# Layers 2 and 3 of a graph network: one tile of every fourth batch fetched row by row by SyncE and ScalarE instead of GpSimd

## The edit

In layer 2 the last tile of every fourth batch is left out of GpSimd's gathers. SyncE fetches its 128 rows with 128 DMAs of one row each, 32 in each of four batches, whose source addresses come from registers that it loads from SBUF, 16 at a time. In rounds two and three ScalarE fetches the last but one tile of these batches in the same way. In layer 3 SyncE fetches the last tile of every fourth batch into a buffer of one tile, and VectorE adds that tile by an instruction of its own; the attributes get four buffers instead of two. GpSimd makes the row numbers for this as integers earlier (in layer 1). Semaphores are renamed or shared.

```diff
+EVERY = 4
+ONE_LOAD = 16
@@ stage_gcn, gpsimd
+            pool.wait_ge(S["slots_in0"].sem, S["slots_in0"].n + 128)
+            nc.gpsimd.tensor_copy(K["row_numbers"][0:QT, :, :], K["tile_ids"][0:QT, :, :, 3])
+            for h in range(2):
+                nc.gpsimd.tensor_scalar(K["dir_numbers"][0:QT, 4 * h:4 * h + 4, :], K["tile_ids"][0:QT, 4 * h:4 * h + 4, :, 0],
+                                        2.0, float(h), ALU.mult, ALU.add)
@@ stage_rgcn (layer 2)
+        def by_rows(l, g):
+
+            return (2 if l else 1) if g % EVERY == EVERY - 1 else 0
+
+        def ring_count(l, g):
+            return 16 * sum(BG - by_rows(k, i) for k in range(l + 1) for i in range(g % RING, 2 * gathers if k < l else g + 1, RING))
+
+        def load_rows(eng, t, quarter, single):
+
+            part = P // EVERY
+            numbers = K["row_numbers"][t % QT:t % QT + 1, t // QT, :]
+            for e0 in range(quarter * part, (quarter + 1) * part, ONE_LOAD):
+                at = some_offsets(eng, numbers, e0, ONE_LOAD, NW * P * R - 1)
+                for u in range(ONE_LOAD):
+                    eng.dma_start(rows[e0 + u:e0 + u + 1, t % SLOTS, :], table[ds(at[u], 1), :]).then_inc(single.sem, 16)
+
+        def runs_done(g):
+
+            h, k = g // gathers, g % gathers
+            return per_half * h + k - RING + 3 if k >= RING else min(gathers + k - RING + 3, per_half) if h else 0
+
@@ sync
+                for k in range(YR):
+                    sp.wait_ge(stored[k].sem, 16 * uses[k] * (l + 1))
+                single = S[f"single{l}"]
                 for g in range(2 * gathers):
-                    turns = l * (2 * gathers // RING) + g // RING + 1
-                    sp.wait_ge(ring[g % RING].sem, 16 * BG * turns)
+                    mine = g // EVERY * EVERY + EVERY - 1
+                    if g % EVERY == 0 and runs_done(mine):
+                        sp.wait_ge(S["summed"].sem, S["summed"].n + n * l + runs_done(mine))
+                    load_rows(sp, mine * BG + BG - 1, g % EVERY, single)
+                    sp.wait_ge(ring[g % RING].sem, ring_count(l, g))
+                    if g == mine:
+                        sp.wait_ge(single.sem, 16 * P * (g // EVERY + 1))
+                        if l:
+                            sp.wait_ge(S[f"single_act{l}"].sem, 16 * P * (g // EVERY + 1))
                     sp.sem_inc(S["landed"].sem, 1)
@@ scalar
+                for k in range(YR):
+                    act.wait_ge(stored[k].sem, 16 * uses[k] * (l + 1))
+                for g in range(EVERY - 1, 2 * gathers, EVERY):
+                    if runs_done(g):
+                        act.wait_ge(S["summed"].sem, S["summed"].n + n * l + runs_done(g))
+                    for quarter in range(EVERY):
+                        load_rows(act, g * BG + BG - 2, quarter, S[f"single_act{l}"])
+                    act.wait_ge(S[f"single_act{l}"].sem, 16 * P * (g // EVERY + 1))
@@ gpsimd
-                        for u in range(g * BG, (g + 1) * BG):
+                        for u in range(g * BG, (g + 1) * BG - by_rows(0 if isinstance(l, int) else 1, h * gathers + g)):
                             to, t = (h * HT + u) % SLOTS, h * HT + u
@@ stage_directional (layer 3), sync
+            def load_attr(b):
+                if b >= MRING:
+                    need(sp, S["attr_turned"], b - MRING + 1)
+                sp.dma_start(attr[:, b % MRING, :, :], attrs[:, b * BG:(b + 1) * BG, :]).then_inc(attr_in[b % MRING].sem, 16)
+
+            load_attr(0)
+            load_attr(1)
+            for b in range(2 * nt):
+                mine = b // MRING * MRING + MRING - 1
+                if b + 2 < 2 * nt:
+                    load_attr(b + 2)
+                if b % MRING == 0 and b:
+                    need(sp, S["c_made"], NG * b)
+                t, part = mine * BG + BG - 1, P // MRING
+                numbers = K["dir_numbers"][t % QT:t % QT + 1, t // QT, :]
+                for e0 in range(b % MRING * part, (b % MRING + 1) * part, ONE_LOAD):
+                    at = some_offsets(sp, numbers, e0, ONE_LOAD, 2 * NW * P - 1)
+                    for u in range(ONE_LOAD):
+                        sp.dma_start(single[e0 + u:e0 + u + 1, :], table[ds(at[u], 1), :]).then_inc(S["single3"].sem, 16)
@@ gpsimd
-                for u in range(BG):
+                for u in range(BG - (b % MRING == MRING - 1)):
@@ vector
+                    if r == MRING - 1:
+                        need(v, S["single3"], 16 * P * (i + 1), half * 16 * P * bodies)
...
+                        if own:
+                            made = nc.vector.tensor_tensor(msg[:, r, e - 1, :], bank[:, (e - 1 - s) * F:(e - s) * F],
+                                                           single[:, :], ALU.add)
```

More of the change, by code:

```diff
@@ L40 @@
 SLOTS = RING * BG
+EVERY = 4
+ONE_LOAD = 16
 GROUPS_T = [(0, 4), (4, 8), (8, 11), (11, 14)]
 assert HT % SLOTS == 0 and HT % (MRING * BG) == 0 and HT % 4 == 0 and HP % 4 == 0 and QP <= P
-assert HP - HT == 2 * BG and NW - 1 <= 2 * BG
+assert HP - HT == 2 * BG and NW - 1 <= 2 * BG and HT // BG % EVERY == 0
 PS_, LS = P, -(-E // P)
@@ L147 @@
     "ring6": "in its seventh",
+    "single0": "rows that SP loads one by one, layer 2's first round",
+    "single1": "second",
+    "single2": "third",
+    "single_act1": "rows that scalar loads one by one, layer 2's second round",
+    "single_act2": "third",
+    "single3": "rows of layer 3's table that SyncE loads one by one",
+    "slots_in2": "layer 3: attributes of batches 2, 6, ..",
+    "slots_in3": "of batches 3, 7, ..",
     "landed": "batches of rows that are there, in their order, layer 2",
     "runs_in": "edges of the tiles of layer 2 and 3's runs, a run to a partition",
[L150 to L153, removed]
     "attr_made": "a batch's attributes, masked and split",
@@ L190 @@
     "right_taken": "right half by vector",
-    "y_stored0": "the window's rows of the table are in DRAM, windows 0, 4, ..",
+    "y_stored0": "rows of layer 2's or 3's table are in DRAM, windows or turns 0, 4, ..",
     "y_stored1": "windows 1, 5, ..",
@@ L208 @@
     "t_taken": "copied out, with the constant",
[L209 to L212, removed]
     "base_made": "a bank of the nodes' own share of h Wu, in PSUM",
@@ L1815, in stage_nodes0 @@
     passed(S, bank_out=len(ACT_BANKS), bank_out_v=len(DVE_BANKS), bank_summed=nb, var_made=1, root_made=1, norm_ready=1,
-           normed=len(NORM_ACT), normed_v=len(NORM_DVE), x_turned=nb, x_back=nb, p_made=nb)
+           normed=len(NORM_ACT), normed_v=len(NORM_DVE), x_turned=nb, x_back=nb, p_made=nb, locs_turned=6, locs_back=6)
 def stage_gcn(nc, S, top, d, K):
@@ L1983, in turn_ids @@
                 if i:
-                    pe.wait_ge(S["ids_back"].sem, i)
+                    need(pe, S["locs_back"], i)
                 for k in range(4):
@@ L1987, in turn_ids @@
                                                K["ident"][0:n, 0:n])
-                last.then_inc(S["ids_turned"].sem, 1)
+                last.then_inc(S["locs_turned"].sem, 1)
             turn_ids(0)
@@ L2018, in ids_back @@
                 at = slice(h * HT, (h + 1) * HT)
-                act.wait_ge(S["ids_turned"].sem, i + 1)
+                need(act, S["locs_turned"], i + 1)
                 if kind < 2:
                     nc.scalar.activation(K[("loc1", "types")[kind]][:, h * HP:(h + 1) * HP], bank[:, 0:HP], ACT.Copy)\
-                        .then_inc(S["ids_back"].sem, 1)
+                        .then_inc(S["locs_back"].sem, 1)
                 elif kind == 2:
-                    nc.scalar.activation(K["rel_rows"][:, at], bank[:, 0:HT], ACT.Copy).then_inc(S["ids_back"].sem, 1)
+                    nc.scalar.activation(K["rel_rows"][:, at], bank[:, 0:HT], ACT.Copy).then_inc(S["locs_back"].sem, 1)
                 else:
                     nc.scalar.activation(K["dir_rows"][:, at], bank[:, 0:HT], ACT.Copy, scale=2.0, bias=float(h))\
-                        .then_inc(S["ids_back"].sem, 1)
+                        .then_inc(S["locs_back"].sem, 1)
             for i in ACT_BANKS:
@@ L2154, in _ @@
                     batches(act, n // 2, batch)
[L2155 to L2158, removed]
+                    continue
+                if l == L - 1:
+                    act.wait_ge(S["w2_turned"].sem, 1)
+                    nc.scalar.activation(w2T[:, :], bank[:, 0:2 * F], ACT.Copy).then_inc(S["w2_back"].sem, 1)
+                    act.wait_ge(S["fold_made"].sem, 1)
+                    nc.scalar.activation(K["W2Wu"][:, :], bank[:, 0:2 * F], ACT.Copy).then_inc(S["fold_back"].sem, 1)
+                for k in range(YR):
[6 more added lines that the diff above has]
+                    act.wait_ge(S[f"single_act{l}"].sem, 16 * P * (g // EVERY + 1))
         @block.gpsimd
@@ L2162, in _, with gather_round @@
             nc.gpsimd.memset(K["w1e_wide"][:, :, :, :], 0.0).then_inc(S["zeroed"].sem, 1)
-            with pool.Fori(0, L) as l:
+            def gather_round(l):
```

(47 more changed lines are left out.)

## The computation

```python
def rgcn_conv(x, src, dst, etype, W, root, bias):        # layer 2, called three times
    msg = x[src]
    seg = dst * r + etype
    sums = segment_sum(msg, seg, n * r)
    cnt = segment_sum(ones, seg, n * r)
    h = (sums / maximum(cnt, 1.0)[:, None]).reshape(n, r, -1)
    return einsum('nrf,rfo->no', h, W) + x @ root + bias

def directional_msg(x, src, dst, edge_attr, req, W1, b1, W2, b2, n_nodes):   # layer 3, once for each half of the edges
    m = concatenate([x[src], edge_attr, req_e], axis=-1)
    h = relu(m @ W1 + b1) @ W2 + b2
    return segment_sum(h, dst, n_nodes)

u = relu(rgcn_conv(x, ..., W1, root1, b1))
u = relu(rgcn_conv(u, ..., W2, root2, b2))
x = layernorm(x + rgcn_conv(u, ..., W3, root3, b3))
h = (1 + eps) * x + directional_msg(first half) + directional_msg(second half)
x = layernorm(x + relu(h @ Wu + bu))
```

## The kernel as it stood

| | |
|---|---|
| median of 3 runs | 7340.76 us (7340.02 to 7348.5) |
| profiled execution | 7337.76 us, span 7336.1 us |
| busy: TensorE, VectorE, ScalarE, GpSimd | 4026.5, 3627.3, 1016.1, 4612.3 us |
| gathers of layer 2: count, time from first to last start | 2352, from 3095.8 to 6204.0 us |
| gathers of layer 3 | 784, from 6247.7 to 7265.3 us |
| mean granted TensorE clock | 0.686 of full speed |

### One profiled run, no edit

How to read it: one execution, slowest core, us unless ns; L and a number is a source line. 1 busy time by engine, 2 the same in 40 slices (tenths; PEclk the granted TensorE clock), 3 DMA queues, 4 the chain that set the end, 5 groups by cost and what they waited for, 6 DMA issues and landing times. The chain is left out here.

```text
span 7336.1 us, 94949 instructions
## 1 busy us (share of the span) xinstructions
PE 4026.5 (55%) x24517; PEld 3505.3 (48%) x24525; DVE 3627.3 (49%) x8648; ACT 1016.1 (14%) x2015; POOL 4612.3 (63%) x4812
## 2 busy tenths in 40 slices
PE   1035764656658888877777833333633333555555
PEld 0023543555547777667666532323423333554554
DVE  8999886666668777434444322222322222332323
ACT  1000001222225433311111100000100000111111
POOL 3777776777760100177777477777477776777674
PEclk6555555666669999866666766666766666777778
DMA  2000002333346200222222322222322221322221
GB/s 72 10 2 2 2 4 73 105 108 107 105 113 233 75 0 0 81 52 52 52 52 52 103 52 52 52 52 52 106 52 52 52 52 44 72 58 56 55 57 45
DMA packets 422341, 443.28 MB, mean 60 GB/s; under 512 B 314460, under 2 KB 329910, under 8 KB 422002
## 3 DMA queue, kind: packets, MB, share of 16 engines
q0 software_dynamic: 152688, 264.85, 14.4%
q1 hardware_dynamic: 260614, 124.34, 6.3%
q10 hardware_dynamic: 8928, 52.83, 1.8%
HBM read 339.63 MB, written 108.40 MB: 61 GB/s over the span
## 5 line engine op out<-in xcount | busy, mean ns | idle before, releaser
L2178 POOL DMA_INDIRECT Y_rows<-scratch_Y,rel_rows x2352 | 2256.4, 959 | 902.7 <-issue 716.2
L2332 PE MATMUL acc<-Y_rows,onehot 128*128 x5040 | 977.5, 381 | 1412.6 <-SPq L2123 1301.0
L2332 PEld LDWEIGHTS acc<-Y_rows,onehot 128*128 128x128 f32 x5040 | 943.5, 292 | 1440.4 <-issue 1440.3
L2227 DVE TENSOR_SCALAR onehot<-col,loc,edge_weight 128x128 f32<-128x128 f32 x2520 | 667.9, 368 | 1485.4 <-PE acc L2332 1485.4
L2472 POOL DMA_INDIRECT T_rows<-scratch_T,dir_rows x784 | 755.6, 964 | 305.7 <-issue 246.9
L1395 POOL DMA_INDIRECT Q_rows<-scratch_Q,rows x806 | 764.5, 949 | 267.5 <-issue 222.6
L934 POOL DMA_INDIRECT scratch_rec<-scatter_recs,scatter_rows x782 | 773.2, 989 | 250.3 <-issue 231.4
L1547 PE MATMUL psum_h<-PN,onehotT 128*128 x1612 | 521.4, 464 | 409.3 <-ACT attr_termsT L1502 214.3
L1547 PEld LDWEIGHTS psum_h<-PN,onehotT 128*128 128x128 f32 x1612 | 423.1, 321 | 473.3 <-issue 436.3
L2581 PE MATMUL acc<-w1e_wide,attrT 112*128 112x128 f32 x1568 | 301.4, 349 | 361.8 <-DVE messages L2497 332.0
L2581 PEld LDWEIGHTS acc<-w1e_wide,attrT 112*128 112x128 f32 x1568 | 266.0, 254 | 387.8 <-DVE messages L2497 343.7
(11 more groups left out here) (484 smaller groups left out, 6615.2 us busy)
## 6 DMA issues: line engine op xcount, KB each, us to landing
scratch_c<-c_gamma ACTq DMA_DIRECT2D x62, 832.0 KB
c_in<-scratch_c SPq DMA_DIRECT2D x62, 832.0 KB, 4.4
scratch_Y<-Y_window SPq DMA_DIRECT2D x75, 512.0 KB, 2.6
Y_rows<-scratch_Y,rel_rows POOLq DMA_INDIRECT x2352, 2.5
slots<-scratch_rec SPq DMA_DIRECT2D x806, 2.0 KB
Q_rows<-scratch_Q,rows POOLq DMA_INDIRECT x806
T_rows<-scratch_T,dir_rows POOLq DMA_INDIRECT x784
scratch_rec<-scatter_recs,scatter_rows POOLq DMA_INDIRECT x782
```

The costliest lines, as they stand in the source:

```text
L2178: nc.gpsimd.indirect_dma_start(rows[:, to, :], None, table, bass.IndirectOffsetOnAxis(ap=K["rel_rows"][:, t:t + 1], axis=0))\
L2227: made = nc.vector.tensor_scalar(oh[:, h, u, :], K["col"][:, 0:P], loc[:, t], K["weight"][:, t], ALU.is_equal, ALU.mult)
L2332: added = nc.tensor.matmul(ps[:, ds(win[u], P)], oh[:, h, u, :], rows_f[:, ds(at[u], F)], start=False, stop=True, skip_group_check=True)
```

## Expected

GpSimd's gathers were taken to set the pace in layer 2's rounds and layer 3: 84 moved gathers x 1.27 = 106 us, less 10 us for landing, leaves 96, so 7341 - 96 = 7245 us, range 7222 to 7440.

## Timing with the edit

New time over old: 0.9921, so faster.

The changed kernel takes 7285.59 us (median of 4 runs, 7278.52 to 7293.13) against 7344.63 us for the one before in the same runs: ratio 0.9921, 95% interval 0.9907 to 0.9936. That is 59 us less, where 96 were forecast. The profiled execution has a span of 7276.8 us against 7336.1.

A forecast was written before the change was run, and what follows sets the result against it.

The forecast's parts named there:

- the sum: Layers 2 and 3: 84 gathers off GpSimd at 1.27 us give 106 us, less 10 us kept back, 96 us.
- 10 had been held back: Ends of four stages: 10 us kept back for the 2.5 us landing that the last single rows may show.
- A gather's period of 1.27 us, times the gathers moved, is the gain where gathers set the pace.: Layers 2 and 3: GpSimd's path shortens by 84 x 1.27 = 106 us.
- All three rounds of layer 2 are paced by gathers.: Layer 2: GpSimd's gathers set the pace; 14 moved in round one, 28 in each of rounds two and three.
- The waits quoted for the forecast: TensorE's waits for SyncE's signal of landed rows, 1140 us in the stretch read; layer 3's adds wait too.
- Layer 3's 14 gathers gain 18 us.: Layer 3: gathers set the pace, so the 14 moved off GpSimd shorten its path at 1.27 us each.
- the rival: Layers 2 and 3: SyncE sets the pace at 75 us a tile, 7565 us; slower had chance 0.30.
- A row costs SyncE 0.52 us, so 128 rows take 66 us, and the loads of row numbers are unknown.: SyncE's queue: 128 rows fit barely within 70 us of 55 gathers; eight row-number loads per tile have no profile row.
- The slower side of the forecast: Loads and landing make a tile 75 us; 56 groups lose 4 us each, 7565 us; slower had chance 0.30.

## Afterwards

### Why the forecast of faster held and its sum did not

The time fell from 7345 to 7286 us, 0.8%, inside the forecast range (7222 to 7440) and in the forecast direction, but by 59 us where 96 were forecast. **The main cause is the one forecast, in two of the four stages only: in layer 2's rounds two and three GpSimd's gathers set the pace, and taking 28 of them off GpSimd made each round 34 us shorter.** Around it stand one gain that was forecast and did not come, one that turned into a loss, and one that nobody forecast. That the total missed by no more than 37 us is in part luck, as errors cancel: by the table below the moved tiles gained 71 us less than the sum had for them, and 24 us came from elsewhere and 10 had been held back.

Three kernels take the total apart, each against the kernel before in the same runs and good to 8 to 12 us. With GpSimd's conversions alone (the three instructions that make the row numbers) the kernel before took 0.9973 of its time, 20 us less. With the change in layer 2 and the conversions, but layer 3 as before, it took 0.9876, so the moved tiles of layer 2 gain 71 us more, about what two rounds of 34 us give. With the whole change it took 0.9921, so layer 3's part gives 33 us back.

By stretch, from the profiled executions (span 7336.1 to 7276.8 us, -59.3), in us. A stretch begins at the first store of a round's table, the last at that of layer 3's. The trace with the conversions alone is from a later set of runs, in which the kernel before was 8 us faster, so the split is good to some us:

| stretch | all | conversions alone | rest: moved tiles | forecast for the tiles |
|---|---|---|---|---|
| ahead of layer 2 | +6.0 | +7.5 | -1.5 | 0 |
| layer 2, round one | -10.2 | -8.9 | -1.3 | -18 |
| round two | -42.2 | -7.8 | -34.4 | -35 |
| round three | -41.0 | -6.8 | -34.2 | -35 |
| layer 3 and output | +28.1 | -8.0 | +36.1 | -18 |
| sum | -59.3 | -24.0 | -35.3 | -106, less 10 held back |

1. *"A gather's period of 1.27 us, times the gathers moved, is the gain where gathers set the pace."* Right for rounds two and three: 28 times 1.27 us are 35.6 us, and 34.4 and 34.2 came. In the kernel before, TensorE waited 1277.8 of the 2118 us of these two rounds for SyncE's signal that rows have landed, and it works off a batch in about 5 us. The Trainium skill states, in "Trainium Kernel Development and Optimization", section "Key Constraints", that DMAs from SyncE, ScalarE and GpSimd run on the same 16 DMA engines, so that issuing from several engines saves only the issue time. This trace agrees on the saving: the gain is the time that GpSimd had spent on issuing the moved gathers, and the DMA share of these rounds hardly changes, 0.21 against 0.22.

2. *"All three rounds of layer 2 are paced by gathers."* This step failed for round one. There TensorE, ScalarE and VectorE also pick each edge's relation weight, a chain of 16.3 us a batch (VectorE's first step of it comes 60 times, from 3136.7 to 4098.4 us in the kernel before), and TensorE waited for landed rows only 23.2 us in the whole round of the kernel before. The waits quoted for the forecast were taken from 4400 us on, that is from rounds two and three and layer 3. With round one's gathers put back to GpSimd the round took 1057.6 us against 1056.2, and the kernel 7285.55 against 7285.59 us: the 14 gathers moved there gained 1.4 us of the 18 forecast, which cannot be told from nothing.

3. *"Layer 3's 14 gathers gain 18 us."* This step failed and cost most: the moved tiles made layer 3 36 us longer, and with layer 3 alone put back the kernel took 7247 us, 38 less than with it. The cause is the hand-over of the one buffer of the single tile. SyncE needs 66 us for 128 rows, which fits into a group of four batches; but it may not start the next tile until VectorE has added the last one, which happens only at the end of the fourth batch. And VectorE waits for the single rows ahead of that batch's first add, though only the last add reads them. So loading and adding take turns: in one group VectorE begins 1.1 us behind the last row, its adds take 8.4 us, and SyncE's next row follows 1.7 us later, 11 us in which SyncE fetches no rows. A group became 75.5 us on average (13 groups from 6164.28 to 7145.48 us) where layer 3's four batches of gathers had taken 72.8; 14 times 2.7 us are 38, about the loss. SyncE waited 124.6 us in all for that add, and VectorE 184.9 us for the rows:

```profile
DVE messages L2566 <- DMA T_single<-scratch_T: 184.9, 12, 17.2
DVE messages L2566 <- DMA T_rows<-scratch_T,dir_rows: 166.9, 32, 8.9
POOL T_rows L2536 <- DVE messages L2570: 54.6, 10, 6.5
```

(Waits of the changed kernel in layer 3: us in total, times, longest.) The last line closes the loop: GpSimd, which was to gain, now waits for the add that waits for the rows. With two buffers SyncE's wait fell to 0.9 us, VectorE's for the single rows was gone, a group took 69.9 us and the kernel 7217 us, 0.9836 of before. (In that kernel VectorE's loop is also written out. The wait moved down to the last add, with one buffer, was not tried.) The forecast had named this stage the most exposed and the buffer as the reason, but put it into the rival and not into the sum. The Trainium skill lists "Double-buffer for performance" under "Best Practices" in "Trainium Kernel Development and Optimization". The run with two buffers agrees: layer 3 with the output took 1062.9 us with two and 1129.6 with one.

4. *"A row costs SyncE 0.52 us, so 128 rows take 66 us, and the loads of row numbers are unknown."* The total was right by luck, as its parts were not: 32 rows go out in 14.4 to 14.7 us with a register load among them, 0.46 us a row, and register loads and the attribute load bring a quarter to 16.6 us. In layer 2, where a ring of seven batches is the buffer, this fits: rounds two and three got their full gain with both queues busy. (The time to fit into is that of 54 gathers there and not 55, 68 us and not 70; it still fits.) The slower side of the forecast, SyncE too slow by itself at 75 us a tile in all four stages, did not occur. Layer 3 did show 75 us a group, but the loads are inside the 66 us and the landing took 1.1; the rest is the hand-over of point 3. The 7565 us of that side also lay outside the range given, whose ends were not worked out.

5. *Not in the forecast:* three conversions on GpSimd, 10 us of work off the critical path that make the row numbers, changed how long its indirect DMAs take elsewhere. Put alone into the kernel before (with the two tables that they fill) they gave 20 us (0.9973 of before, 0.9962 to 0.9983), since a gather of layers 2 and 3 then takes 0.944 us instead of 0.955, four stretches gain 7 to 9 us each, and the scatters at the start lose 10. About a third of the measured 59 us comes from this and has nothing to do with moving tiles. Why it happens is open. It is not the places of the tables in SBUF (7338 us with those alone, gathers 0.955) and not the written-out loop (7334 us, gathers 0.955); and the scatters, which run long before the conversions, change too, so for them the instructions' presence in the program counts. What in the program does it was not tried.

The 10 us held back for landing at the ends of four stages were not needed in layer 2; at the end of layer 3 VectorE waited once for 15.6 us for the last single rows, as part of point 3.

### What to carry to other kernels

Read the waits of every stage that a change touches, and not of one stretch for all: here one of three equal-looking rounds had only 23 us to give. When a slow producer works ahead for one consumer, count the time from its buffer being given back to the next use, not the period: with one buffer, 66 us of loading in a period of 70 is too long, with two it is not. Look also at where the consumer's wait stands: here it held up four adds of which one needed the rows. And put what a change adds beside the main work into the kernel by itself before crediting the idea with the gain: a third of the gain was a side effect of three small instructions.

### What the runs showed that was not expected

- GpSimd's indirect DMAs change their length by about 11 ns with other code in its program: gathers of layers 2 and 3 take 0.955 us in three kernels without the three conversions and 0.944 us in five with them, scatters at the start 0.958 us without and 0.969 to 0.970 with them; the gathers of layer 0 take 0.944 us in both kinds (medians).
- With all of layer 3's gathers on GpSimd, one step in 112 takes 3.1 us instead of 1.25; with one tile in four batches moved these gaps are gone, which is worth 11 us. The cause is open.
- A DMA of one row of 512 bytes with its source address in a register takes SyncE's queue 0.225 us by itself and 0.46 us from one to the next, ScalarE's 0.232 us by itself (medians over 5376 and 3584 rows).
